# First tile by column halves, and the order of two preparations around it

**Profile.** The page is one execution under the profiler, slowest core; times in us unless marked ns, Lnnn a source line. Parts: engine busy times, 40 slices in busy tenths (PEclk is TensorE's granted clock), DMA queues, the critical chain, the costliest instruction groups (busy, mean ns, idle before and its releaser), DMA issues.

```text
span 184.3 us, 3184 instructions
## 1 busy us (share of the span) xinstructions
PE 171.9 (93%) x867; PEld 136.6 (74%) x867; DVE 122.6 (66%) x249; ACT 79.2 (43%) x135; POOL 106.9 (58%) x168
## 2 busy tenths in 40 slices
PE   5999999799999999999999999999999999999940
PEld 1436686588878778888888888888888888889840
DVE  4888885986756567484948575756667464729770
ACT  5464648637361615244444424242425253323400
POOL 4277677852245656738383938374665748145682
PEclk9999999999999999999999999999999999999997
DMA  4959998740001101010101010101101010100112
GB/s 100 356 136 341 373 399 319 203 115 4 0 2 57 52 10 57 0 57 4 57 0 57 4 57 2 59 10 51 52 9 57 0 57 0 60 0 0 59 57 114
DMA packets 6703, 15.41 MB, mean 84 GB/s; under 512 B 1312, under 2 KB 1312, under 8 KB 6688
## 3 DMA queue, kind: packets, MB, share of 16 engines
q0 software_dynamic: 2560, 8.39, 13.2%
q1 hardware_dynamic: 4128, 6.83, 10.4%
HBM read 11.02 MB, written 4.20 MB: 83 GB/s over the span
## 4 chain that ended last, share of the span: by engine, by line
PE 80%; DVE 6%; DMA 3%; issue 3%; POOL 2%; ACT 2%; DVEq 1%; POOLq 1%; ACTq 0%
PE ps_z L731 17%; PE ps_y L731 17%; PE ps_z L738 9%; PE ps_y L738 8%; PE ps_m L783 7%; PE ps_m L784 7%; PE ps_hT L712 4%; PE ps_gT L712 4%; PE ps_h2T L712 3%; DMA xs<-in_x,token_of 2%; POOL out_rows L298 1%; DVE bn L559 1%; PE ps_m L731 1%; DMA tid<-in_token_ids 1%; POOL out_rows_dram L303 1%
## 5 line engine op out<-in xcount | busy, mean ns | idle before, releaser
L267 POOL TENSOR_SCALAR var<-mv 128x1 f32<-128x1 f32 x35 | 8.3, 237 | 53.2 <-DVE mv L580 49.1
L596 DVE SCALAR_TENSOR_TENSOR gu<-ps_z,rs_in,silu 128x512 f32<-128x512 f32 x18 | 13.5, 751 | 30.4 <-ACT silu L360 29.2
L360 ACT ACTIVATE silu<-ps_z,rs_in 128x512 f32<-128x512 f32 x18 | 12.4, 687 | 33.2 <-PE ps_z L738 31.1
L783 PE MATMUL ps_m<-half_sign,h2T_hi 128*128 128x512 f32 x56 | 23.2, 414 | 0.2
L259 POOL DMA_INDIRECT xs<-in_x,token_of x16 | 17.2, 1075 | 9.2 <-DVE token_of L512 5.2
L269 POOL TENSOR_TENSOR rs<-var,minus_half 128x1 f32<-128x1 f32 x35 | 20.5, 587 | 2.9
L784 PE MATMUL ps_m<-half_sign,h2T_lo 128*128 128x512 f32 x56 | 22.0, 393 | 0.0
L731 PE MATMUL ps_y<-ct_hi,gT_hi 128*128 x72 | 21.2, 416 | 0.6 <-ACT gT_hi L368 0.3
L731 PE MATMUL ps_z<-ct_hi,hT_hi 128*128 x72 | 20.1, 402 | 1.3 <-issue 0.9
L368 ACT ACTIVATE gT_hi<-ps_gT 128x512 fp32r<-128x512 f32 x18 | 10.7, 595 | 24.0 <-PE ps_gT L712 24.0
L298 POOL TENSOR_TENSOR out_rows<-xs,scaled 128x512 f32<-128x512 f32 x15 | 19.3, 1284 | 1.2 <-issue 1.1
(11 more groups left out here) (150 smaller groups left out, 322.9 us busy)
## 6 DMA issues: line engine op xcount, KB each, us to landing
raw<-in_ctx_t SPq DMA_DIRECT2D x4, 1024.0 KB, 8.3
w_raw<-in_weight SPq DMA_DIRECT2D x1, 1024.0 KB, 13.2
wt_raw<-in_weight_t SPq DMA_DIRECT2D x1, 1024.0 KB, 16.1
xs<-in_x,token_of POOLq DMA_INDIRECT x16, 5.4
bias_bc<-in_bias SPq DMA_DIRECT2D x1, 256.0 KB, 16.8
alpha<-alpha_dram SPq DMA_DIRECT2D x1, 256.0 KB, 4.5
out_rows_dram<-out_rows,token_of POOLq DMA_INDIRECT x15, 2.9
tid<-in_token_ids SPq DMA_DIRECT2D x1, 8.0 KB, 1.6
```

The costliest lines, as they stand in the source:

```text
L596: v.scalar_tensor_tensor(gu[:], z_bank(i)[:], rs1_in[:, i:i + 1], silu[:], ALU.mult, ALU.mult)\
L783: t.matmul(ps[:, cols], hi[:, blk], sign, start=(k == 0), stop=False)
```

**Timings so far.**

| what | value |
|---|---|
| time, median of 3 (lowest to highest) | 185.93 us (185.91 to 186.5) |
| profiled execution: time, span | 186.49 us, 184.3 us |
| TensorE busy, 0 to 28 us; 28 to 34 us; 34 to 40 us | 24.30, 5.35, 5.06 us |
| TensorE busy, 40 to 46 us; 90 to 170 us | 6.00, 80.00 us |
| VectorE busy, 0 to 28 us | 22.07 us |
| ScalarE busy, 0 to 28 us | 14.68 us |
| normalization L352, one of 128x512 | 729 ns |
| low part of a block L466, one of 128x512 | 683 ns |
| TensorE clock granted, 0 to 170 us | 1.00 of full speed |

**Reference program.**

```python
def _L0_xattn_ref(hidden_states, token_ids, Wg, Wu, Wd):     # called with Wg = Wu = Wd = ctx
    expert_ids = jnp.minimum(clip(token_ids) // (25000 // 4), 3)
    for e in range(4):
        g = silu(einsum('bsd,fd->bsf', hidden_states, Wg[e]))
        u = einsum('bsd,fd->bsf', hidden_states, Wu[e])
        y = einsum('bsf,df->bsd', g * u, Wd[e])
        out = where(expert_ids == e, y, out)

x = x + _L0_xattn_ref(_layernorm(x), tokens, ctx, ctx, ctx)      # 2048 tokens, D = 512
x = x + (_layernorm(x) @ binarized(weight).T + bias)
```

**Change tried.** The first tile (item 0) is normalized in two column halves, the left on ScalarE and the right on VectorE; its transposes go into two banks, and ScalarE copies and VectorE subtracts by halves as well. VectorE makes the first two low blocks of expert 0 after the item table instead of ahead of it, and the other two after the statistics of tile 1. ScalarE and VectorE read tile 1's number before the first tile's statistics. ScalarE makes all four high blocks of expert 2 behind the second silu and the third normalization; before, two stood ahead of the first gate's copy. TensorE has 16 instead of 18 and 0 instead of 2 filling matmuls around the first transposes.

```diff
 ScalarE
-            norm1(0)
-            make_hT_hi(0)
+            left, right = COL_HALVES
             act.wait_ge(s_item_tile, 1)
-            norm1(1)
+            tile_1 = load(act, item_tile, 1, NT - 1)
+            act.wait_ge(s_stats1, 1)
+            a.activation(h[:, left], xs[:, left], ACT.Identity, bias=mv1[:, 0, 0:1], scale=-1.0).then_inc(s_h, 1)
+            act.wait_ge(s_hT_ps_left, 1)
+            a.activation(hT_hi[:, left], ps_hT[:, left], ACT.Copy).then_inc(s_hT_hi_left, 1)
+            act.wait_ge(s_hT_ps, 1)
+            a.activation(hT_hi[:, right], ps_half[:, right], ACT.Copy).then_inc(s_hT_hi, 1)
+            norm1(1, tile_1)
             make_hT_hi(1)
             make_silu(0)
-            prep_hi(2, FIRST_HALF)
             make_gT_hi(0, gT_hi)
             make_silu(1)
             norm1(2)
-            prep_hi(2, SECOND_HALF)
+            prep_hi(2)
             make_hT_hi(2)
 VectorE
             after("touched")
-            prep_lo(0, FIRST_HALF)
             step("items_of", ...)
...
+            prep_lo(0, FIRST_HALF)
+            dve.wait_ge(s_item_tile, 1)
+            tile_1 = load(dve, item_tile, 1, NT - 1)
             stats1(0, 0)
+            dve.wait_ge(s_stats1, 1)
+            right = COL_HALVES[1]
+            v.tensor_scalar(h[:, right], xs[:, right], mv1[:, 0, 0:1], -1.0, ALU.subtract, ALU.mult)\
+             .then_inc(s_h_right, 1)
+            stats1(1, tile_1)
             prep_lo(0, SECOND_HALF)
-            stats1(1, load(dve, item_tile, 1, NT - 1))
-            rest(hT_lo, ps_hT, hT_hi, s_hT_hi, s_hT_lo, 0)
+            for ps, cols, s_hi in zip((ps_hT, ps_half), COL_HALVES, (s_hT_hi_left, s_hT_hi)):
+                dve.wait_ge(s_hi, 1)
+                lo = v.tensor_tensor(hT_lo[:, cols], ps[:, cols], hT_hi[:, cols].bitcast(f32), ALU.subtract)
+            lo.then_inc(s_hT_lo, 1)
 TensorE
+            def transpose1_first():
+                for b in range(KD):
+                    if b == 0:
+                        pe.wait_ge(s_h, 1)
+                    if b == KD // 2:
+                        pe.wait_ge(s_h_right, 1)
+                    block = slice(b * P, (b + 1) * P)
+                    last = t.transpose((ps_hT if b < KD // 2 else ps_half)[:, block], h[:, block], ident[:])
+                    if b == KD // 2 - 1:
+                        last.then_inc(s_hT_ps_left, 1)
+                last.then_inc(s_hT_ps, 1)
...
                 for k in range(KD):
+                    if right is not None and k == KD // 2:
+                        pe.wait_ge(right, 1)
...
-                pe.wait_ge(s_hT_hi, i + 1)
+                if i == 0:
+                    pe.wait_ge(s_hT_hi_left, 1)
+                else:
+                    pe.wait_ge(s_hT_hi, i + 1)
...
-            warm(18)
+            warm(16)
...
-            transpose1(0)
-            warm(2)
+            transpose1_first()
```

More of the change, by code:

```diff
@@ L138, in xattn_ffn @@
         s_h = sem("s_h")
+        s_h_right, s_hT_ps_left, s_hT_hi_left = sem("s_h_right"), sem("s_hT_ps_left"), sem("s_hT_hi_left")
         s_hT_ps, s_hT_hi, s_hT_lo = sem("s_hT_ps"), sem("s_hT_hi"), sem("s_hT_lo")
@@ L346, in prep_hi, with norm1 @@
                     a.activation(ct_hi[:, at:at + D], raw[:, w, k], ACT.Copy).then_inc(s_prep_hi, 1)
-            def norm1(j):
-                tile = load(act, item_tile, j, NT - 1) if j > 0 else 0
+            def norm1(j, tile=None):
+                if tile is None:
+                    tile = load(act, item_tile, j, NT - 1)
                 act.wait_ge(s_stats1, j + 1)
@@ L723, in transpose2, with by_hi @@
                 transpose(ps_h2T, lambda b: h2[:, b * P:(b + 1) * P]).then_inc(s_h2T_ps, 1)
-            def by_hi(ps, hi, ct, expert, start=False, stop=False, cols=slice(0, D), prepared=None):
+            def by_hi(ps, hi, ct, expert, start=False, stop=False, cols=slice(0, D), prepared=None, right=None):
                 for k in range(KD):
+                    if right is not None and k == KD // 2:
+                        pe.wait_ge(right, 1)
                     if prepared is not None:
@@ L747, in product1 @@
                     pe.wait_ge(s_prep_hi, prep_no[i, KD - 1] + 1)
-                by_hi(z_bank(i), h_hi(i), ct_hi, expert, start=True)
+                by_hi(z_bank(i), h_hi(i), ct_hi, expert, start=True, right=s_hT_hi if i == 0 else None)
                 if 0 < i < E:
```

**Effect.** The kernel needs nearly the same time, 0.43% more.

The change made the kernel slower: 186.98 us (median of 6, 186.85 to 187.15) against 186.02 us (median of 6, 185.91 to 186.5), a ratio of 1.0043 with a 95% interval of 1.0026 to 1.0059. The profiled execution after took 186.96 us with a span of 184.8 us; the one before took 186.49 us, 184.3 us of span, and so lies at the top of the range of the kernel before.

A forecast was written before the change was run, and what follows sets the result against it. VectorE and ScalarE set the pace until the fourth item's first product at 34.94 us, then TensorE, nearly without a gap. The third item's high copy, 0.2 us early with the gather's 0.4, gave about -0.2 us: 185.7 us, range 185.1 to 186.5.

The forecast's parts named there:

- The head start of the first tile: Opening: halves let TensorE start about 0.7 us earlier; only about 0.2 us reaches the first gate and the second product.
- The second silu's 0.5 us: ScalarE: the first gate's copy no longer waits behind expert 2, so the second silu starts up to 0.5 us before 22.18.
- The second pair's price: ScalarE: the second pair, 1.14 us, ahead of the third item's high copy makes silu start to copy start 3.55 us.
- the gather's gain: First gather, freed from the low parts leaving 7.87 us: lands 0.4 us earlier, a little likelier than not.
- the early case: Third item's high copy at 24.8 us, 0.2 early, if the first gather also lands 0.4 us earlier.
- The strongest way to slower: Opening: gather not shortened, VectorE's wait for the second tile eats the head start, expert 2's four blocks delay 0.7 us: 186.6 us.

**Why the prediction was wrong.**

The prediction said 185.7 us, a little faster; the kernel took 186.98 us, 0.96 us more than before. The main cause is the place of expert 2's high parts. That move alone, made in the kernel before, gave 186.95 us against 186.16 us on the same chip; taken back in the kernel after, it gave 186.03 us. The move leaves ScalarE idle for 1.64 us ahead of the first gate's copy, where the first pair had stood at no cost, and puts that pair ahead of the third item's high copy, which comes 1.08 us later. The step that failed is the starting point. The kernel before was traced twice, and the prediction had only the first trace, in which expert 2's matrix landed late, and with it the first gate's copy and the third item's high copy came late, and the first gather's issue took longer than in any other trace. The second trace, with a span of 183.6 instead of 184.3 us, is the more usual one, and against it the kernel after lost 0.80 us at the fourth item's first product.

- **The head start of the first tile: right in mechanism, too large in size.** The prediction had TensorE start 0.7 us earlier by halves, VectorE let only 0.2 us of it through, and the first gather's issue, freed from the low parts beside it, give 0.4 us more. The 0.4 us came from an issue of 1.56 us in the first trace of before. In three other traces with the same opening it took 1.33 to 1.34 us, and after the change 1.17 us, so 0.16 us were to be had. Against the second trace of before TensorE's first product started 0.36 us earlier (14.60 for 14.96), the first gate 0.25 us earlier (19.14 for 19.39), and 0.23 us of it reached the fourth item's first product. VectorE does hold the rest back: with expert 2 in two pairs and one more instruction in VectorE's list the first product started 0.96 us earlier than in the second trace (14.00), but the first gate only 0.31 us (19.08), and the first gather had started 0.17 us earlier already. VectorE's half of the normalization took 0.38 us, where about 0.25 us had been counted. With expert 2 left in place and VectorE's list shifted by one instruction, the rest of the change made the kernel 0.48 us faster (185.54 against 186.02 us).
- **The second silu's 0.5 us: the term that failed.** The prediction credited the move of expert 2 with up to 0.5 us at the second silu, because the first gate's copy had stood behind the first pair of blocks. That was so in the one trace of before that was read, where the pair waited 1.15 us for its matrix and ran from 20.65 us. In a second trace of the same kernel the pair ran from 19.27 to 20.42 us, in ScalarE's gap ahead of the first gate's copy at 20.89 us. There was nothing to win: with the move alone the second silu started at 21.91 us, against 21.86 us in that trace. Nor is a late matrix always dear: in two later traces with the first pair in front, the pair waited 0.73 and 1.10 us for its matrix and started at 20.02 and 19.47 us, and the second silu came at 21.89 and 21.55 us, within about 0.1 us of where it came without that wait, counted from the first gather's start.
- **The second pair's price: right mechanism, counted from the wrong start.** The prediction took 3.55 us from the silu's start to the third item's high copy; after, it is 3.43 us (21.62 to 25.05). It compared this with a copy at 24.94 us, found the copy 0.2 us late without the gather's gain and 0.2 us early with it, and put the early case into its sum although it called it only a little likelier. The copy at 24.94 us was that late for the same late matrix, and in the second trace of before it started at 24.25 us. Against that, the kernel after is 0.80 us late at the copy and 0.80 us late at the fourth item's first product (35.04 for 34.24), from which TensorE runs nearly without a gap to the last stage. The strongest way to slower that the prediction named, four blocks that delay the chain by 0.7 us for 186.6 us, is close to what happened in its delay, though not in its conditions: the gather did shorten a little, and VectorE's wait for the second tile was the 0.28 us that had been counted (0.25). The traced execution had been taken for the usual one, though at 186.49 us it stood at the top of the three times.
- **A term that the prediction did not have.** The bias addition of the last tile on VectorE started 0.46 us after the normalization that releases it, where it had been 0.10 us, and the scalings and the last stores follow it. One unused memset at the start of VectorE's list of the kernel before gave the same idle time (0.66 for 0.31 us) and 186.29 against 186.02 us; in the changed list with expert 2 in two pairs, one took it away (0.31 us again). The cost hangs on the instruction's place in the list, not on what the change does.

The three parts by their own ratios, -0.29% for the opening, +0.17% for the place in the list and +0.45% for expert 2, sum to +0.33%; the change measured +0.43%, with an interval of 0.26 to 0.59%. That it is the landing of expert 2's matrix that spreads the kernel before fits its two traces. It also fits that with the blocks moved behind, where nothing waited for that matrix, the spans lay within 0.4 us (7 runs), against 0.8 us for the kernel before (18 runs on the same chip). It was not shown for each run, and it is not the whole of it: with the pairs put back in the kernel after the spans lay within 0.4 us as well (12 runs).

**What to carry to other kernels.**

Before work is moved within an engine's list, look at the idle time at its present place over more than one execution: a block that a late transfer makes expensive in one trace may fill a gap in most others, and moved, it leaves the gap empty (1.64 us here) and stands on the chain instead. Check the time and the span of the profiled execution against the others before its rows are taken for the usual case, and hold a changed kernel against more than one trace of the old one: against the first trace the head start looked like 0.50 us at the first gate, against the second it was 0.25 us. And time a change of a few tenths of a microsecond also with a harmless instruction added: a shift of one place in an engine's list cost 0.27 us here, beside a gain of 0.48 us.

**What the runs showed of the hardware that was not expected.**

The bias addition of the last tile reacted to the same release 0.10 or 0.46 us after it, according to its place. VectorE was idle before it for 0.31 us in both traces of the kernel before and with the move of expert 2 alone, 0.66 us with the list one place longer ahead of it (in the kernel after, in it with expert 2 put back, and in the padded kernel before), and 0.31 us again with the list two places longer. In the built list of the kernel after, waits and register instructions included, it stands at place 448 counted from 0; in the kernel before at 447, and with the short wait back at 449. What makes that place slow was not shown. The Trainium skill (Runtime: NRT & Kernel Launch, Instruction fetch mechanics) says that engines refill their instructions in blocks of 256 and that crossing into the next block is mostly hidden; no run here shows where such a block began.

The gathers' issue on GpSimd lengthened beside VectorE's subtractions of two fp32 tiles in SBUF: the first one took 1.33 to 1.56 us in four traces with them and 1.17 us in three without, the third one 0.94 to 0.95 us without and 1.47 us with them. The Trainium skill (GPSIMD Engine Reference, Key points) says that GpSimd shares its SBUF interfaces with VectorE and contends with VectorE instructions that have two SBUF inputs; these durations agree. But in the opening the lengthening showed only in gathers that began while subtractions ran: the fifth one of the kernel after began at 13.81 us, had a pair of subtractions beside it from 13.99 us on, and took 0.95 us. What in a gather's first part is slowed was not shown.
